# Attention mask written into the score banks by TensorE instead of added by VectorE, in a six-layer local-attention stack

## Chip, cores and metric

One core of one Trainium2 chip runs the whole kernel. The metric is the device time of one execution in microseconds, from launch to end. Times of parts come from one execution recorded by the hardware profiler.

## What is computed

`x` is (4, 512, 128). A front part (causal attention, cross attention over 77 context rows, two layer norms) is followed by six layers, each an attention layer and a gated feed-forward layer with a residual. The change lies in the attention layer, cut to what matters:

```python
qkv = shift_tokens(x) @ Wqkv[i]             # 128 -> 3 * 1024, 16 heads of 64
q, k = l2norm(q) * qs, l2norm(k) * ksc      # then rotary tables
# windows of 32 queries, each over its own and the previous 32 keys
sim = einsum('bhwie,bhwje->bhwij', bq, bk2) * QK_SCALE
sim = where(mask, -finfo.max, sim)          # mask: key after query, over 32 back, or padding
attn = softmax(sim, -1)
out = einsum('bhwij,bhwje->bhwie', attn, bv2)
```

The mask depends only on the place in the window and on whether the window is the first of its batch row.

## The kernel before

The six layers are in `stack`. The work is cut into 96 tiles of 128 tokens: four tiles (`GPB`) are a batch row, four rows (`BATCH`) a layer, 24 rows (`NIT`) in all. Each engine runs a function `body(it, j, t)` for t from below 0 to above 95; the orders in these bodies are written by hand, and engines meet only at semaphores (`s["..."]`). The pipeline spreads one tile over several bodies: in TensorE's body t stand, in this order, `attend(t - 4)` (attention times values, 128 small matmul records, L1182), the value projections of tile t-1 (two groups of three 512-column matmuls, L1100 to L1102), the first two projections of tile t, `transpose_k` (L1122), `out_proj` (L1195), half of `transpose_prob` (L1157), `scores(t - 2)` (L1144), the other half of `transpose_prob`, `transpose_x` (L1083), the other projections, `transpose_q` (L1112), and, spread over the four tiles of a row, the feed-forward matmuls of an earlier row (L1204, L1212 to L1214, and L1240 after the scores of the tile j = 1).

`scores(t)` waits until VectorE has read the score banks 4 and 5 of the tile before (`bank_turn(.., "dif", ..)`), then until ScalarE has copied q and k, and issues 64 small matmuls, each to its own 32 x 64 place (the trace shows two records for each). All are written with `start=True`: each overwrites its place. Both banks together are `both_scores`, 128 x 1024.

VectorE's body t: `square_sum` (L1538), `score_mask(t - 3)` (L1587, waits for the scores), `add_ffn` in the tile j = 2 (L1644, waits for L1240), `sin_part(t - 1, 1)` (L1531), `score_max` (L1593, waits for `masked`), `score_sub` (L1600, sets `dif`), then cosine and sine parts (L1520, L1531), sums, the inverse roots in nine short steps (L1558 to L1579), and `add_attention` (L1622, waits for `out_proj`). TensorE may write the next projection only when the sine part has read the bank (`ab`). `mask` is a constant of 128 x 2 x 128 f32 with 0 and -1e30, one half for the first tile of a batch row and one for the others; it is the same for all eight groups of 128 columns.

GpSimd does rotation sums, normalisations and the product of the feed-forward part; SyncE issues the DMAs.

Of the kernel before, what the change touches and what calls it, by code (L numbers as in the profile page):

```python
# [7 lines left out]
ALU = mybir.AluOpType  # L8
# [3 lines left out]
F32R = mybir.dt.float32r  # L12
I32 = mybir.dt.int32

P = 128
D = 128
BATCH, SEQ = 4, 512
GPB = SEQ // P
# [5 lines left out]
PAIRS = HEADS // 2  # L24
# [108 lines left out]
def bcast(ap, axis, n):  # L133

    u = ap.unsqueeze(axis)
    shape = list(u.shape)
    shape[axis] = n
    return u.broadcast_to(shape)
# [718 lines left out]
def stack(nc, part, a, k, out):  # L857
# [3 lines left out]
    banks, bank, stream, ident, mask, rot = (k[n] for n in ("banks", "bank", "stream", "ident", "mask", "rot"))  # L861
# [3 lines left out]
    def sb(name, shape, dt=F32):  # L865
        return part.enter_context(nc.sbuf_tensor(name, shape, dt))

    def sem(name):
        return part.enter_context(nc.semaphore(name))
# [29 lines left out]
    f_nT_lo = sb("f_nT_lo", [P, SEQ], F32R)  # L899
    f_v = sb("f_v", [P, 2, SEQ])  # L900
    f_h = sb("f_h", [P, 3, SEQ])
    st = sb("st", [P, GPB, 6])
    mv = sb("mv", [P, GPB, 2])
    root_w = bank[6][:, 0:0 + NROOT + GPB]
    root_t = bank[6][:, 128:128 + NROOT + GPB]
    both_scores = banks[:, 4 * 512:6 * 512]
# [3 lines left out]
    total = v_own[:, 0:2, :].rearrange("p a (b d) -> p (a b) d", d=D)  # L910

    names = dict(
        zeroed="edges_zeroed", wq_in="wq_in", wk_in="wk_in", wv_in="wv_in", wo_in="wo_in", wf_in="ffn_weights_in", w2_in="ffn_w2_in", ln_in="ffn_norm_weights_in",
        xs_r="xs_ready", xt_p="xT_made", xt_r="xT_ready", xlo="x_low_ready", proj0="even_projections_made", proj1="odd_projections_made", ab="cos_sin_ready",
        sqr="squares_ready", red="square_sums_ready", nr="norms_ready", root="root_steps", lnw="ffn_variance_ready",
        rotd="rotated", qn="q_normed", kn="k_normed", v_r="values_ready",
        qT_p="qT_made", kT_p="kT_made", qT_r="qT_ready", kT_r="kT_ready", sc="scores_made", masked="scores_masked",
        maxed="max_ready", dif="scores_less_max", ex="exp_ready", summed="prob_sums_made", ps="prob_sums_inverted",
        pn="prob_normed", pT_p="probT_made", pT_r="probT_ready", av="av_made", av_r="attT_ready",
        wo_p="attn_out_made", added="attn_added", fx="ffn_x_shifted_in", st="ffn_statistics_made", mv="ffn_moments_ready",  # L920
# [3 lines left out]
    s = {key: sem(name) for key, name in names.items()}  # L924

    def on(t):
        return 0 <= t < TILES
# [38 lines left out]
    def rounds(body):  # L966
        for it in range(-1, NIT + 3):
            for j in range(GPB):
                body(it, j, GPB * it + j)

    with nc.Block() as block:
# [96 lines left out]
        def _(pe):  # L1068
            turn = {0: (s["v_r"], 2 * TILES), 1: (s["v_r"], 2 * TILES)}

            def bank_turn(b, reader, value):

                if b in turn:
                    pe.wait_ge(*turn[b])
                turn[b] = (s[reader], value)
# [39 lines left out]
            def transpose_k(t, half):  # L1115
                if not on(t):
                    return
                bank_turn(2 + half, "kT_r", 2 * t + half + 1)
                pe.wait_ge(s["kn"], t + 1)
                for c in range(4):  # L1120
                    pair = 4 * half + c
                    last = pe.transpose(bank[2 + half][:, P * c:P * c + P], qk_c[:, t % 2, 1, P * pair:P * pair + P], ident[:, :])  # L1122
                last.then_inc(s["kT_p"], 1)

            def scores(t):

                if not on(t):
                    return
                bank_turn(4, "dif", t + 1)  # L1130
                bank_turn(5, "dif", t + 1)
                pe.wait_ge(s["qT_r"], 2 * t + 2)
                pe.wait_ge(s["kT_r"], 2 * t + 2)
                pe.nop(nofuse=True)
                j = t % GPB
                for c in range(4):
                    for half_w in range(2):
                        for par in range(2):
                            for wpar in range(2):
                                for hp in range(2):  # L1140
                                    pair, w = 2 * c + par, 2 * half_w + wpar
                                    r = slice(64 * hp, 64 * hp + 64)
                                    o = 64 * par + WIN * wpar
                                    last = pe.matmul(  # L1144
                                        bank[4 + hp][o:o + WIN, P * c + 64 * half_w:P * c + 64 * half_w + 64],
                                        qT[r, pair, WIN * w:WIN * w + WIN],
                                        kT[r, pair, P * j + WIN * w:P * j + WIN * w + 64],
                                        start=True, stop=True)
                last.then_inc(s["sc"], 1)

            def transpose_prob(t, half):
# [92 lines left out]
            def body(it, j, t):  # L1244
# [30 lines left out]
                    ffn_gate(it - 2, 0)  # L1275
                transpose_k(t - 1, 0)

            pe.wait_ge(s["zeroed"], 5)
            rounds(body)

        @block.scalar
        def _(act):
# [51 lines left out]
            def exponentials(t, half):  # L1334
                if not on(t):
                    return
                act.wait_ge(s["dif"], t + 1)
                need(act, s["pT_p"], 2 * t - 3 + half)
                act.activation(prob[:, t % 2, 512 * half:512 * half + 512], sdif[:, 512 * half:512 * half + 512],
                               ACT.Exp).then_inc(s["ex"], 1)  # L1340
# [44 lines left out]
            def body(it, j, t):  # L1385
# [30 lines left out]
                exponentials(t - 2, 0)  # L1416
                exponentials(t - 2, 1)

            act.wait_ge(s["zeroed"], 5)
            rounds(body)  # L1420

# [85 lines left out]
        def _(dve):  # L1507
# [26 lines left out]
            def square_sum(t, kind):  # L1534
                if not on(t):
                    return
                dve.wait_ge(s["sqr"], 4 * t + 2 * kind + 2)
                dve.tensor_reduce(ssq[:, t % 2, HEADS * kind:HEADS * (kind + 1)],  # L1538
                                  sq[:, :, :].rearrange("p n (h d) -> p (n h) d", d=DH), AX.X, ALU.add).then_inc(s["red"], 1)
# [39 lines left out]
                    ins = dve.scalar_tensor_tensor(out=y, in0=u, scalar=1.875, in1=y, op0=ALU.add, op1=ALU.mult)  # L1579
                ins.then_inc(s["nr" if n == CHAIN else "root"], 1)  # L1580

            def score_mask(t):
                if not on(t):
                    return
                dve.wait_ge(s["sc"], t + 1)
                x = both_scores.rearrange("p (c s) -> p c s", s=P)
                dve.tensor_tensor(x, x, bcast(mask[:, 1 if t % GPB == 0 else 0, :], 1, PAIRS), ALU.add).then_inc(s["masked"], 1)  # L1587

            def score_max(t):
                if not on(t):  # L1590
                    return
                dve.wait_ge(s["masked"], t + 1)
                dve.tensor_reduce(smax[:, :], both_scores.rearrange("p (c s) -> p c s", s=64), AX.X, ALU.max).then_inc(s["maxed"], 1)  # L1593

            def score_sub(t):
                if not on(t):
                    return
                dve.wait_ge(s["maxed"], t + 1)
                need(dve, s["ex"], 2 * t)
                dve.tensor_tensor(sdif[:, :].rearrange("p (c s) -> p c s", s=64), both_scores.rearrange("p (c s) -> p c s", s=64),  # L1600
                                  bcast(smax[:, :], 2, 64), ALU.subtract).then_inc(s["dif"], 1)
# [33 lines left out]
            def add_ffn(r):  # L1635
                if not row_on(r):
                    return
                rows_of = slice((r % BATCH) * GPB, (r % BATCH + 1) * GPB)
                if r == NIT - 1:
                    sum_rows()  # L1640
                dve.wait_ge(s["w2_p"], r + 1)
                x = stream[:, rows_of, :] if r < NIT - 1 else total[:, rows_of, :]
                b = bank[ffn_bank(r, "out")][:, :].rearrange("p (j d) -> p j d", d=D)
                dve.tensor_tensor(x, b, x, ALU.add).then_inc(s["fadd"], 1)  # L1644
# [11 lines left out]

            def body(it, j, t):
                square_sum(t - 1, 0)
                score_mask(t - 3)
                if j == 2:  # L1660
                    add_ffn(it - 3)
                sin_part(t - 1, 1)
                score_max(t - 3)
                score_sub(t - 3)
                cos_part(t - 1, 2)
                sin_part(t - 1, 2)
                cos_part(t - 1, 3)
                sin_part(t - 1, 3)
                square_sum(t - 1, 1)
                if j == 1:  # L1670
                    ffn_statistics(it - 2)
                prob_sum(t - 3)
                root_step(t - 1, 0)
                prob_inv(t - 3)
                root_step(t - 1, 1)
                root_step(t - 1, 2)
                root_step(t - 1, 3)
                root_step(t - 1, 4)
                root_step(t - 1, 5)
                root_step(t - 1, 6)  # L1680
                root_step(t - 1, 7)
                root_step(t - 1, 8)
                cos_part(t, 0)
                root_step(t - 1, 9)
                sin_part(t, 0)
                add_attention(t - 4)
                cos_part(t, 1)

            rounds(body)

# [27 lines left out]
```

## Time and profile before

| | |
|---|---|
| time, median of 3 runs | 1801.8 us (1794.27 to 1804.09) |
| profiled execution, first to last instruction | 1802.4 us |
| TensorE matmul busy | 1631.2 us, 91% |
| TensorE weight load busy | 1364.9 us, 76% |
| VectorE busy | 1537.9 us, 85% |
| ScalarE busy | 1189.2 us, 66% |
| GpSimd busy | 1361.9 us, 76% |
| mean granted TensorE clock | 0.954 of full speed |

Read the busy shares with care: matmuls are pipelined and their ends are modelled, so records of one engine overlap, and a busy share near 90% doesn't by itself say that an engine is the limit. Whether it is can be read from what it waits for. The profile gives no time for the profiled execution other than its span.

### The profile page before, as it was taken

Reading aid. Unit: us, or ns where it says so; the run is one execution under the profiler, and the core shown is the slowest. Engines: PE = TensorE matmul, PEld = TensorE weight load, DVE = VectorE, ACT = ScalarE, POOL = GpSimd, SP = SyncE. Lnnn points to the kernel's source line nnn. Section 1 sums busy time; section 2 is a strip of 40 time slices with the busy share of each in tenths; the row PEclk is TensorE's granted clock in tenths of the full one; section 3 lists DMA queues with packets and bytes.
Section 4 is the critical chain, followed back from the end, with each engine's and each line's share of the span. In section 5 each row is a group of like instructions: output and inputs, shape, how many; then the busy total and the mean of one; then the engine's idle time right before and its main releaser. Section 6 shows DMA issues by size and latency. Waiting matters only on the chain.

```text
span 1802.4 us, 77413 instructions
## 1 busy us (share of the span) xinstructions
PE 1631.2 (91%) x32727; PEld 1364.9 (76%) x32727; DVE 1537.9 (85%) x3223; ACT 1189.2 (66%) x2281; POOL 1361.9 (76%) x971
## 2 busy tenths in 40 slices
PE   6688869889899999999999999999999999999996
PEld 4445547778788888788888788887888887888875
DVE  6588679988888998889989899988899998899982
ACT  4455646666676676676668667766777775686763
POOL 4355557788778887778878788887888787788863
PEclk9789979999999999999999999999999999999998
DMA  3644211111311210312212121213112122111111
GB/s 103 257 157 171 77 43 47 44 41 35 102 41 47 60 44 26 108 44 53 55 41 84 53 53 43 61 35 102 41 47 61 44 84 61 41 39 49 40 44 53
DMA packets 81130, 118.48 MB, mean 66 GB/s; under 512 B 41691, under 2 KB 55188, under 8 KB 80660
## 3 DMA queue, kind: packets, MB, share of 16 engines
q1 hardware_dynamic: 80210, 113.27, 21.5%
q8 instruction: 262, 4.29, 1.0%
q14 instruction: 80, 0.66, 0.1%
q10 hardware_dynamic: 578, 0.26, 0.1%
HBM read 38.72 MB, written 21.32 MB: 33 GB/s over the span
## 4 chain that ended last, share of the span: by engine, by line
PE 75%; issue 5%; DVE 4%; POOL 1%; DMA 1%; ACT 0%; SPq 0%; DVEq 0%; ACTq 0%; POOLq 0%
PE banks L1182 10%; PE banks L1195 9%; PE banks L1100 9%; PE banks L1102 7%; PE banks L1101 7%; PE banks L1144 7%; PE banks L1157 5%; PE banks L1122 4%; PE banks L1112 4%; PE banks L1240 4%; PE banks L1212 2%; PE banks L1214 2%; PE banks L1213 2%; PE banks L1083 1%; DVE stream L1644 1%
## 5 line engine op out<-in xcount | busy, mean ns | idle before, releaser
L1436 POOL TENSOR_TENSOR qk_c<-qk_c,qk_s 128x1024 f32<-128x1024 f32 x192 | 459.1, 2391 | 174.8 <-DVE qk_s L1531 174.5
L1444 POOL TENSOR_TENSOR qk_c<-qk_c,nrm 128x1024 f32<-128x1024 f32 x192 | 362.4, 1903 | 60.6 <-DVE nrm L1579 60.6
L1520 DVE TENSOR_TENSOR qk_c<-banks,rot 128x512 f32<-128x512 f32 x384 | 261.9, 682 | 44.8 <-ACT sq L1307 44.0
L1100 PE MATMUL banks<-high,xT 128*128 128x512 f32 x576 | 277.4, 482 | 16.9 <-DVE qk_s L1531 10.7
L1347 ACT COPY pT<-banks 128x512 f32<-128x512 f32 x192 | 112.6, 587 | 226.6 <-PE banks L1157 226.6
L1531 DVE TENSOR_TENSOR qk_s<-banks,rot 128x512 f32<-128x512 f32 x384 | 261.8, 682 | 0.0
L1307 ACT ACTIVATE sq<-banks 128x512 f32<-128x512 f32 x384 | 237.2, 618 | 24.3 <-PE banks L1102 15.3
L1102 PE MATMUL banks<-high,xT 128*128 128x512 f32 x576 | 238.1, 413 | 0.7 <-issue 0.6
L1101 PE MATMUL banks<-low,xT 128*128 128x512 f32 x576 | 236.5, 411 | 0.6 <-issue 0.6
L1538 DVE TENSOR_REDUCE ssq<-sq 128x16 f32<-128x1024 f32 x192 | 232.5, 1211 | 0.0
L1182 PE MATMUL banks<-pT,v_own 64*64 64x32 f32 x6144 | 193.3, 220 | 22.7 <-issue 22.7
L1182 PE MATMUL banks<-pT,v_back 64*64 64x32 f32 x6144 | 193.4, 221 | 20.6 <-issue 20.5
L1452 POOL TENSOR_TENSOR prob<-prob,pinv 128x512 f32<-128x512 f32 x192 | 196.3, 1043 | 19.3 <-DVE pinv L1615 12.7
L1182 PEld LDWEIGHTS banks<-pT,v_back 64*64 64x64 f32 x6144 | 167.3, 135 | 39.0 <-issue 39.0
L1195 PEld LDWEIGHTS banks<-wo,attT 128*128 128x128 f32 x1536 | 185.8, 191 | 9.5 <-issue 1.3
L1195 PE MATMUL banks<-wo,attT 128*128 128x128 f32 x1536 | 187.0, 275 | 0.9 <-ACT f_v L1382 0.4
L1182 PEld LDWEIGHTS banks<-pT,v_own 64*64 64x64 f32 x6144 | 169.1, 136 | 23.8 <-issue 23.8
L1100 PEld LDWEIGHTS banks<-high,xT 128*128 128x128 f32 x576 | 114.6, 199 | 53.9 <-issue 19.9
L1144 PE MATMUL banks<-kT,qT 64*32 64x64 f32 x12288 | 143.8, 225 | 11.1 <-issue 11.1
L1354 ACT COPY attT<-banks 128x512 f32<-128x512 f32 x192 | 113.4, 592 | 58.2 <-PE banks L1182 57.7
L1144 PEld LDWEIGHTS banks<-kT,qT 64*32 64x32 f32 x12288 | 127.3, 105 | 28.5 <-issue 28.5
L1315 ACT COPY v_own<-banks 128x512 f32<-128x512 f32 x192 | 114.5, 596 | 35.5 <-PE banks L1102 32.9
(158 smaller groups left out, 3670.5 us busy)
## 6 DMA issues: line engine op xcount, KB each, us to landing
v_back<-v_own SPq DMA_DIRECT2D x96, 384.0 KB, 3.6
front_raw<-in_L_ffn_Wqkv_dram SPq DMA_DIRECT2D x18, 512.0 KB, 5.5
v_back<-v_own SPq DMA_DIRECT2D x72, 128.0 KB, 2.4
w_high<-high SPq DMA_DIRECT2D x15, 512.0 KB, 2.7
w_low<-low SPq DMA_DIRECT2D x15, 512.0 KB, 4.0
high<-w_high SPq DMA_DIRECT2D x15, 512.0 KB, 5.2
low<-w_low SPq DMA_DIRECT2D x15, 512.0 KB, 6.3
wo<-in_L_ffn_Wo_dram SPq DMA_DIRECT2D x6, 512.0 KB, 5.0
```

What stands on the lines that cost most here:

```text
L1100: pe.matmul(bank[n % 2][:, :], xT[:, 1, lo:lo + P], w_hi[:, col:col + 512], start=True, stop=False)
L1101: pe.matmul(bank[n % 2][:, :], xT[:, 0, lo:lo + P], w_lo[:, col:col + 512], start=False, stop=False)
L1102: pe.matmul(bank[n % 2][:, :], xT[:, 0, lo:lo + P], w_hi[:, col:col + 512], start=False, stop=True).then_inc(s[("proj0", "proj1")[n % 2]], 1)
L1144: last = pe.matmul(bank[4 + hp][o:o + WIN, P * c + 64 * half_w:P * c + 64 * half_w + 64], qT[r, pair, WIN * w:WIN * w + WIN], kT[r, pair, ...
L1182: last = pe.matmul(bank[to[half_w]][64 * hp:64 * hp + 64, 64 * pair + WIN * wpar:64 * pair + WIN * wpar + WIN], v, pT[r, 4 * hp + pair // ...
L1195: last = pe.matmul(bank[7][:, 0:D], attT[:, c, :], wo[:, t // (BATCH * GPB) % 2, c, :], start=(c == 0), stop=(c == PAIRS - 1))
L1307: act.activation(sq[:, n % 2, :], bank[n % 2][:, :], ACT.Square).then_inc(s["sqr"], 1)
L1436: pool.tensor_tensor(x, x, qk_s[:, kind, :], ALU.add).then_inc(s["rotd"], 1)
L1444: pool.tensor_tensor(x, x, bcast(nrm[:, t % 2, HEADS * kind:HEADS * (kind + 1)], 2, DH), ALU.mult).then_inc(s[("qn", "kn")[kind]], 1)
L1520: dve.tensor_tensor(qk_c[:, t % 2, kind, 512 * half:512 * half + 512].rearrange("p (h d) -> p h d", d=DH), bank[n % 2][:, :].rearrange("p ...
L1531: dve.tensor_tensor(dst[:, :, ::-1, :], b, bcast(table(t, 2 * kind + 1).rearrange("p (r d) -> p r d", r=2), 1, 8), ALU.mult).then_inc(s["a ...
L1538: dve.tensor_reduce(ssq[:, t % 2, HEADS * kind:HEADS * (kind + 1)], sq[:, :, :].rearrange("p n (h d) -> p (n h) d", d=DH), AX.X, ALU.add). ...
```

## The change

Two constants are added in SBUF, the identity and the mask rounded to fp32r, made once by ScalarE at the start of the stack. In each tile TensorE first multiplies identity and mask into banks 4 and 5 (one 512-column matmul for each, with the mask repeated four times by its access pattern, `start=True`), and the score matmuls now accumulate (`start=False`). `score_mask` and its semaphore are gone; `score_max` waits for the scores itself.

```diff
+    ident_r = sb("ident_r", [P, P], F32R)
+    mask_r = sb("mask_r", [P, 2, P], F32R)
...
                 bank_turn(4, "dif", t + 1)
                 bank_turn(5, "dif", t + 1)
+                kind = 1 if t % GPB == 0 else 0
+                for n in range(2):
+                    pe.matmul(bank[4 + n][:, :].rearrange("p (c s) -> p c s", s=P), ident_r[:, :],
+                              bcast(mask_r[:, kind, :], 1, 4), start=True, stop=False)
                 pe.wait_ge(s["qT_r"], 2 * t + 2)
                 pe.wait_ge(s["kT_r"], 2 * t + 2)
                 pe.nop(nofuse=True)
...
-                                        start=True, stop=True)
+                                        start=False, stop=(c == 3 and half_w == 1))
...
+            pe.wait_ge(s["mask_in"], 1)
             pe.wait_ge(s["zeroed"], 5)
...
+            act.copy(ident_r[:, :], ident[:, :])
+            act.copy(mask_r[:, :, :], mask[:, :, :]).then_inc(s["mask_in"], 1)
             act.wait_ge(s["zeroed"], 5)
...
-            def score_mask(t):
+            def score_max(t):
                 if not on(t):
                     return
                 dve.wait_ge(s["sc"], t + 1)
-                x = both_scores.rearrange("p (c s) -> p c s", s=P)
-                dve.tensor_tensor(x, x, bcast(mask[:, 1 if t % GPB == 0 else 0, :], 1, PAIRS), ALU.add).then_inc(s["masked"], 1)
-
-            def score_max(t):
-                if not on(t):
-                    return
-                dve.wait_ge(s["masked"], t + 1)
                 dve.tensor_reduce(smax[:, :], both_scores.rearrange("p (c s) -> p c s", s=64), AX.X, ALU.max).then_inc(s["maxed"], 1)
...
                 square_sum(t - 1, 0)
-                score_mask(t - 3)
                 if j == 2:
                     add_ffn(it - 3)
                 sin_part(t - 1, 1)
```

## Rows read from the trace of the kernel before

**Rows 1.** The page's chain that ended last, shares of the span by engine.

```profile
PE 75%; issue 5%; DVE 4%; POOL 1%; DMA 1%; ACT 0%; SPq 0%; DVEq 0%; ACTq 0%; POOLq 0%
```

**Rows 2.** Waits of TensorE's matmuls, 265 to 1770 us: total, times, longest.

```profile
PE banks L1182 <- issue: 43.2, 29, 3.9
PE banks L1144 <- issue: 10.5, 7, 1.9
PE banks L1240 <- issue: 6.6, 8, 1.7
PE banks L1100 <- DVE qk_s L1531: 6.1, 10, 2.2
```

**Rows 3.** Waits of its weight loads, the same stretch.

```profile
PEld banks L1083 <- DVE stream L1644: 12.0, 21, 0.6
PEld banks L1100 <- DVE qk_s L1531: 9.7, 12, 2.4
```

**Rows 4.** Waits of VectorE, 300 to 1750 us.

```profile
DVE stream L1622 <- PE banks L1195: 48.5, 68, 1.6
DVE qk_c L1520 <- ACT sq L1307: 33.3, 24, 3.4
DVE stream L1644 <- PE banks L1240: 29.9, 21, 3.0
DVE banks L1587 <- PE banks L1144: 4.6, 6, 1.6
```

**Rows 5.** Busy time in two windows: PE, PEld, DVE, ACT, POOL, clock, DMA share, GB/s.

```profile
300.00:1750.00 1450.00, 1371.29 (x30098) 1183.58 (x30101) 1302.12 (x2610) 1012.77 (x1952) 1182.46 (x816) 0.97 0.20 54
535.60:585.70 50.10, 46.49 (x999) 40.28 (x999) 43.60 (x89) 33.01 (x64) 40.13 (x29) 0.97 0.16 42
```

**Rows 6.** Groups by line: busy, mean ns of one, idle before.

```profile
L1587 DVE TENSOR_TENSOR banks<-banks,mask 128x1024 f32<-128x1024 f32 x96 | 117.5, 1224 | 8.1 <-PE banks L1144 8.1
L1100 PE MATMUL banks<-high,xT 128*128 128x512 f32 x576 | 277.4, 482 | 16.9 <-DVE qk_s L1531 10.7 <-issue 2.5 <-DMA low<-w_low 1.0
L1101 PE MATMUL banks<-low,xT 128*128 128x512 f32 x576 | 236.5, 411 | 0.6 <-issue 0.6
```

**Rows 7.** TensorE matmuls in order of time, 906 to 911 us.

```profile
906.09 0.48 PE L1100 MATMUL banks<-high,xT 128*128 128x512 f32 x1
906.41 0.39 PE L1101 MATMUL banks<-low,xT 128*128 128x512 f32 x1
906.63 0.39 PE L1102 MATMUL banks<-high,xT 128*128 128x512 f32 x1
906.87 1.95 PE L1195 MATMUL banks<-wo,attT 128*128 128x128 f32 x16
908.65 0.60 PE L1157 MATMUL banks<-ident,prob 128*128 128x128 f32 x4
909.18 1.48 PE L1144 MATMUL banks<-kT,qT 64*32 64x64 f32 x128
```

**Rows 8.** The chain in order of time, while the pipeline fills.

```profile
260.49 1.14 DVE banks L1587
...
274.21 1.14 DVE banks L1587
```

**Rows 9.** The same chain around one attend block.

```profile
914.85 1.87 PE banks L1182 x117
916.72 1.13 issue
917.85 0.42 PE banks L1182 x11
...
919.67 0.43 PE banks L1101
```

**Rows 10.** The page's instruction queue.

```profile
q8 instruction: 262, 4.29, 1.0%
```

More of the change, by code:

```diff
@@ L912, in stack @@
     names = dict(
-        zeroed="edges_zeroed", wq_in="wq_in", wk_in="wk_in", wv_in="wv_in", wo_in="wo_in", wf_in="ffn_weights_in", w2_in="ffn_w2_in", ln_in="ffn_norm_weights_in",
+        zeroed="edges_zeroed", mask_in="mask_rounded", wq_in="wq_in", wk_in="wk_in", wv_in="wv_in", wo_in="wo_in", wf_in="ffn_weights_in", w2_in="ffn_w2_in", ln_in="ffn_norm_weights_in",
         xs_r="xs_ready", xt_p="xT_made", xt_r="xT_ready", xlo="x_low_ready", proj0="even_projections_made", proj1="odd_projections_made", ab="cos_sin_ready",
@@ L916, in stack @@
         rotd="rotated", qn="q_normed", kn="k_normed", v_r="values_ready",
-        qT_p="qT_made", kT_p="kT_made", qT_r="qT_ready", kT_r="kT_ready", sc="scores_made", masked="scores_masked",
+        qT_p="qT_made", kT_p="kT_made", qT_r="qT_ready", kT_r="kT_ready", sc="scores_made",
         maxed="max_ready", dif="scores_less_max", ex="exp_ready", summed="prob_sums_made", ps="prob_sums_inverted",
```

## Prediction

> **What bounds the kernel now.** I read the chain first: it lies on TensorE for 75% of the span, on VectorE for 4% [rows 1]. By busy time alone this would be open, since in the steady part (300 to 1750 us) VectorE is busy for 1302 of 1450 us, 90% [rows 5]. So next I read who waits for whom, and the two engines aren't alike. VectorE waits for TensorE: 48.5 us for the output projection, 29.9 us for the feed-forward output, 4.6 us for scores, and 33.3 us for squares whose source is a projection, 116 us together [rows 4]. TensorE waits for VectorE hardly at all: its loads stand 9.7 us for a sine part and 12.0 us for `add_ffn` [rows 3]; for the matmuls the sine wait is 6.1 us [rows 2] and is the same wait. TensorE's largest idle time has no releaser: 43.2 + 10.5 + 6.6 = 60 us of "issue", 44 times, within attend, scores and feed-forward output [rows 2]. So the kernel is paced by what TensorE must issue, with VectorE close behind and with slack. A change that takes 117.5 us from VectorE [rows 6] and gives work to TensorE must be priced on TensorE.
>
> **Removed from VectorE.** 96 additions of 1.224 us are 117.5 us busy [rows 6]. Of these only what TensorE waits for can return:
>
> - Steady part: the 9.7 us in 12 waits of the projection loads for the sine part [rows 3]. The mean is 0.81 us, less than the 1.224 us that come off VectorE's path ahead of these sine parts, so I count all of it: -9.7. The waits behind `add_ffn` (12.0 us) stay: `score_mask` ran there while VectorE waited for the feed-forward output anyway, and that wait grows in its place.
> - Filling: twice the addition stands on the chain itself, 1.14 us each [rows 8]: -2.3.
> - The end: the last scores are followed by a feed-forward output, for which VectorE waits before it takes the maximum; the addition hides under that wait: 0.
>
> The wait for the scores moves from the addition to `score_max`, one sine part later. Behind it are queued the subtraction and the sine parts that free TensorE's banks. It was 4.6 us in 6 times with the earlier place [rows 4], so it costs nothing as long as TensorE's scores don't come later relative to VectorE than 0.6 us more, which is about what the two new matmuls take; any such wait is one of VectorE for TensorE, and then TensorE is the pace anyway.
>
> **Added to TensorE.** Two matmuls with 128 x 512 output per tile. The trace of before has no such pair, so I bound it. Busy time isn't the price, since successive matmuls overlap. From start to start, 512-column matmuls follow each other by 906.63 - 906.41 = 0.22 us, and the first after transposes takes 906.41 - 906.09 = 0.32 us to the next [rows 7]. Lower end: 2 x 0.22 = 0.44 us. Upper end, if nothing overlapped: 0.482 + 0.411 = 0.89 us [rows 6]. The small score matmuls start 909.18 - 908.65 = 0.53 us after the first of four transposes [rows 7], where four back to back take 0.44 (1.78 us for the 16 records of L1195 is 0.11 each, from 906.87 to 908.65); so the change to small tiles costs about 0.09 us, and after a longer matmul perhaps 0.1 more. That gives 0.32 + 0.22 to 0.32, less the 0.09 that is paid already: about 0.5 us. I take 0.51 us for 93 tiles (three fall into the filling, where TensorE waits anyway): +47. Ends: +41 and +83. No idle time before the scores hides it: the only thing in front of L1144 in the waits is "issue" [rows 2], none for q or k. The mask needs no wait of its own, since the banks' turn (`dif`) was waited for there already and was never the last releaser.
>
> The accumulating form costs nothing more: L1101 accumulates and L1100 starts a group, and behind other matmuls both stand 0.22 to 0.32 us apart [rows 7]. The two copies on ScalarE and TensorE's wait for them lie before the first tile, where all wait for GpSimd's zeroing: 0.
>
> **A second cost: instruction supply.** The "issue" stalls aren't random. The instruction queue moved 4.29 MB in 262 packets [rows 10], and TensorE has 2 x 32,727 matmuls and loads, so about 250 listed instructions, and some semaphore ones that aren't listed, to a packet. Between two stalls, 535.6 to 585.7 us, it ran 999 + 999 listed instructions [rows 5], 8 times 250. And a stall lies far into a block: after 117 of the 128 matmuls of attend [rows 9]. An attend block is 128 matmuls and 128 loads, as many instructions as a packet holds, so about one packet boundary falls into each; I read it as a stall where the block has consumed the packet quickly, which is when the boundary lies late. At present 29 attend blocks and 7 of scores stop, 44 stalls with the feed-forward ones.
>
> The Trainium skill, "Runtime: NRT & Kernel Launch", section "Instruction fetch mechanics", says that instructions come in blocks of 256 and that this fetching is hidden by the issue time of the instructions. The trace agrees with the block size (250 listed ones and a few unlisted) and not with the hiding (60 us of stalls in rows 2); by the page's rule this term would be 0, and the time 1802.4 + 47 - 12 = 1837 us.
>
> The change adds four instructions per tile, so the boundaries slide by 4 x 96 = 384 instructions over the run more than a packet holds, and pass through every position of a block. With positions spread evenly, and stops in about the last third of attend and the last fifth of scores, I'd expect some 34 and 17 stops in place of 29 and 7, and fewer at the feed-forward output: 10 more than now. At (43.2 + 10.5) / 36 = 1.5 us each: +15. Ends: 0 (the slower matmuls before the scores give the fetch more time), and +27 when each also brings a spell at half clock. Such spells follow the stalls: after the stop at 916.7 the matmuls run 0.43 us apart, twice 0.22 [rows 9], a granted clock of 1.2 in place of 2.4 GHz. The mean clock of 0.97 [rows 5] is some 43 us in 1450, 1.2 us for each of the 36 stops, 12 us for ten.
>
> **Sum.** 1802.4 + 47 - 9.7 - 2.3 + 15 = 1852 us. The profiled span is within 0.6 us of the median, 1801.8, so no correction.
>
> **Rivals.**
>
> 1. The stalls don't grow and the matmuls are cheap: 1802.4 + 41 - 12 = 1831 to 1837 us. Speaks for it: 36 stops may be as good as any phase gives. Against: the present phase repeats after two rows (2 x 4 tiles), so it samples few positions.
> 2. The matmuls cost their whole busy time, since the 512-column ones can't overlap the switch to the small tiles: +83 and more stalls, 1802.4 + 83 - 12 + 15 = 1888 us. Against: the same engine overlaps them with transposes and with L1195 [rows 7].
> 3. VectorE is the bound in truth, and TensorE's order only hides it: then TensorE has room for the two matmuls, and up to 117.5 us come back, limited by what is left on TensorE. For: 90% busy. Against: 116 us of waits for TensorE. To win, VectorE must cause more than 47 us of TensorE's delay; its visible waits are 9.7 + 12.0 us, so this decides only if a further 26 us are hidden in waits that pass through ScalarE or GpSimd. If these were 50 us, 1802.4 + 47 - 72 = 1777 us.
> 4. Clock gives it back: dense matmuls in each tile keep the clock high through the spells. At most 43 us come back [rows 5]: 1802.4 + 47 - 12 - 43 = 1794 us, faster by 0.4%. The spells follow attend, not scores, so I don't expect it; a third of it, with the rest of the sum unchanged, gives a result within 2% of now.
>
> **Numbers.** My forecast, 1840 to 1870 us: 0.58. Rival 1: 0.22. Rival 2 and dearer: 0.10. Rival 3: 0.03. Rival 4 and mixtures ending near before: 0.07. The likeliest is 1852 us. The range takes in rival 1 and half of the way to rival 2: 1826 to 1880 us, leaving 1 to 2 in 10 out. A measurement of this kernel can tell about 0.5%, 9 us. Faster by more than that: 0.03. Within it: 0.04. Slower: 0.93.
>
> **What would show it.** In the profile after: two 128 x 512 matmuls before L1144's, some 0.2 and 0.3 us apart in starts, so that the scores start about 1.04 us after the first transpose in place of 0.53; the projections' waits for the sine part near 0; VectorE's waits for TensorE up, from 116 us to about 116 + 112 + 47; more "issue" stops in L1182 and above all in L1144. The forecast is wrong if TensorE's stream was held by VectorE through a third engine (then its bodies get shorter elsewhere), if the mask matmuls run in several passes, or if the stops change in number the other way.

## The result and the profile after

The changed kernel is slower: ratio 1.0133, 95% interval [1.0099, 1.0166], which is 24 us (18 to 30 us) on 1802.9 us, the median before. One of its four executions took 8423 us at a granted clock of 0.169 and is left out of the ratio; the other three took 1815.6, 1820.9 and 1825.5 us, so their median is 1820.9 us (1823.2 us, which the expectations below start from, is the median of all four). By the medians alone the change costs 18 us. The way was forecast, the size was not: 1852 us was predicted, with a range from 1826 us.

The profiled execution is the fastest of the three, 1813.8 us from first to last instruction, so the traces of before and after differ by 11 us only. What they show of single waits and distances holds; the sum of a few microseconds is taken from the timed runs.

Busy times of the changed kernel, from the page:

```profile
PE 1655.4 (91%) x32919; PEld 1381.6 (76%) x32919; DVE 1443.1 (80%) x3127; ACT 1184.9 (65%) x2283; POOL 1365.4 (75%) x971
```

VectorE's 96 additions of 1.22 us are gone (its busy time fell by 95 us, since records overlap a little), and TensorE got 192 matmuls. The chain that ended last, by engine, answers to [rows 1]:

```profile
PE 76%; issue 4%; DVE 3%; DMA 3%; POOL 1%; ACT 1%; SPq 1%; ACTq 0%; DVEq 0%; POOLq 0%
```

It is still TensorE's. Its waits from 265 to 1770 us, matmuls first, then weight loads (releaser, total, times, longest), answer to [rows 2, 3]; attend is now L1188, scores L1150, the projections L1102 to L1104:

```profile
PE banks L1188 <- issue: 39.1, 30, 5.2
PE banks L1102 <- DMA low<-w_low: 9.6, 7, 2.4
PE banks L1150 <- issue: 1.9, 6, 0.6
```

```profile
PEld banks L1102 <- issue: 15.2, 31, 1.3
PEld banks L1085 <- DVE stream L1646: 12.2, 21, 0.6
PEld banks L1102 <- DMA low<-w_low: 11.3, 7, 2.5
```

The wait of the projections for the sine part, 9.7 us before, is gone from the list. The stops inside scores fell from 10.5 to 1.9 us, where I had expected more; those of the feed-forward output (6.6 us before in this stretch) are gone too. The waits for `add_ffn` stand, as forecast. New is a wait of 9.6 us for weights at the layer changes: before, TensorE stood in a supply stop of 2.6 to 3.9 us near each layer change, which probably hid that wait.

VectorE waits more for TensorE, 300 to 1750 us, against [rows 4]:

```profile
DVE stream L1646 <- PE banks L1246: 66.7, 21, 3.8
DVE stream L1624 <- PE banks L1201: 64.2, 81, 1.5
DVE qk_c L1529 <- ACT sq L1314: 51.7, 55, 3.3
```

The four waits of [rows 4] went from 116 to 186 us (that for the scores is 2.9 us), and all of VectorE's waits in this stretch sum to 218 us. I had forecast about 275 us.

Now the matmuls in order of time around one group of scores:

```profile
1574.06 0.60 PE L1163 MATMUL banks<-ident,prob 128*128 128x128 f32 x4
1574.42 0.71 PE L1136 MATMUL banks<-mask_r,ident_r 128*128 128x512 f32 x2
1575.06 1.17 PE L1150 MATMUL banks<-kT,qT 64*32 64x64 f32 x98
```

From the first transpose to the first score matmul it is 1575.06 - 1574.06 = 1.00 us; it was 0.53 us [rows 7]. The pair costs 0.47 us per tile (0.51 forecast), although the two records are 437 ns long each. Over all 95 tiles behind the first, the distance from the last transpose to the first score matmul sums to 19.3 us before and 63.7 us after, again 0.47 us per tile.

### The profile page after: what moved, and what is told of

Its sections match the earlier page's. It is cut to its first block, busy times and chain, and to the rows that moved or that the text cites. A ratio compares the mean times of both kernels' runs of the same rounds, so it can differ in the third digit from the quotient of the medians.

```text
span 1813.8 us, 77703 instructions
## 1 busy us (share of the span) xinstructions
PE 1655.4 (91%) x32919; PEld 1381.6 (76%) x32919; DVE 1443.1 (80%) x3127; ACT 1184.9 (65%) x2283; POOL 1365.4 (75%) x971
## 4 chain that ended last, share of the span: by engine, by line
PE 76%; issue 4%; DVE 3%; DMA 3%; POOL 1%; ACT 1%; SPq 1%; ACTq 0%; DVEq 0%; POOLq 0%
PE banks L1188 10%; PE banks L1201 9%; PE banks L1102 9%; PE banks L1150 7%; PE banks L1104 7%; PE banks L1103 7%; PE banks L1163 5%; PE banks L1124 4%; PE banks L1114 4%; PE banks L1246 4%; DMA low<-w_low 2%; PE banks L1136 2%; PE banks L1218 2%; PE banks L1220 2%; PE banks L1219 2%
## 5 line engine op out<-in xcount | busy, mean ns | idle before, releaser
L1102 PE MATMUL banks<-high,xT 128*128 128x512 f32 x576 | 272.7, 473 | 19.7 <-DMA low<-w_low 9.6
L1104 PE MATMUL banks<-high,xT 128*128 128x512 f32 x576 | 234.4, 407 | 0.2 <-issue 0.2
L1188 PE MATMUL banks<-pT,v_back 64*64 64x32 f32 x6144 | 195.1, 221 | 23.0 <-issue 22.9
L1188 PE MATMUL banks<-pT,v_own 64*64 64x32 f32 x6144 | 194.4, 220 | 18.1 <-issue 18.0
L1188 PEld LDWEIGHTS banks<-pT,v_back 64*64 64x64 f32 x6144 | 168.8, 135 | 41.2 <-issue 41.2
L1188 PEld LDWEIGHTS banks<-pT,v_own 64*64 64x64 f32 x6144 | 170.1, 136 | 18.6 <-issue 18.6
L1150 PEld LDWEIGHTS banks<-kT,qT 64*32 64x32 f32 x12288 | 127.6, 105 | 39.8 <-issue 39.5
L1102 PEld LDWEIGHTS banks<-high,xT 128*128 128x128 f32 x576 | 112.7, 196 | 48.0 <-issue 15.3
L1150 PE MATMUL banks<-kT,qT 64*32 64x64 f32 x12288 | 145.5, 225 | 2.4 <-issue 1.9
```

The source lines that it names most:

```text
L1102: pe.matmul(bank[n % 2][:, :], xT[:, 1, lo:lo + P], w_hi[:, col:col + 512], start=True, stop=False)
L1104: pe.matmul(bank[n % 2][:, :], xT[:, 0, lo:lo + P], w_hi[:, col:col + 512], start=False, stop=True).then_inc(s[("proj0", "proj1")[n % 2]], 1)
L1150: last = pe.matmul(bank[4 + hp][o:o + WIN, P * c + 64 * half_w:P * c + 64 * half_w + 64], qT[r, pair, WIN * w:WIN * w + WIN], kT[r, pair, ...
L1188: last = pe.matmul(bank[to[half_w]][64 * hp:64 * hp + 64, 64 * pair + WIN * wpar:64 * pair + WIN * wpar + WIN], v, pT[r, 4 * hp + pair // ...
```

## Experiments

Each time stands beside runs of the kernel before on the same chip, whose median was 1798.5 to 1801.6 us in the later series. Differences to the changed kernel go across series and rest on its three times, so they are good to some 5 us only. A "stop" is a wait of TensorE that the profile puts down to "issue". Waits are for 265 to 1770 us of the run unless said otherwise.

**e1: VectorE's relief alone.** The mask is left out of the computation altogether.

```diff
-                for n in range(2):
-                    pe.matmul(bank[4 + n][...], ident_r[:, :], bcast(mask_r[:, kind, :], 1, 4), start=True, stop=False)
...
-                                        start=False, stop=(c == 3 and half_w == 1))
+                                        start=True, stop=True)
```

> VectorE's relief alone: the changed kernel without its two mask matmuls per tile, the scores overwrite as before, and nothing adds the mask (the softmax runs unmasked, so this leaves the mask out of the computation). Theory A (TensorE paces; VectorE's addition cost only what TensorE visibly waited for, about 10 us of sine waits and 2 to 4 us of filling): 1802.9 - 12 = 1791 us, range 1780 to 1800, with the stops inside the scores back at 5 to 9 of 1.0 to 1.9 us, as before. Rival B (the relief was worth much more through other engines, which is why the change cost 20 us and not 45): 1765 to 1778 us.

1777.0 us, ratio 0.985 [0.9799, 0.9901]: 24.6 us faster by the medians (18 to 36 us by the interval), twice theory A and within rival B. Its waits, matmuls and then loads:

```profile
PE banks L1184 <- issue: 40.8, 28, 4.2
PE banks L1146 <- issue: 6.9, 7, 1.2
PE banks L1102 <- issue: 3.7, 4, 1.5
```

```profile
PEld banks L1184 <- issue: 60.0, 123, 4.3
PEld banks L1146 <- issue: 23.8, 102, 1.4
PEld banks L1102 <- issue: 15.2, 31, 1.7
```

The matmuls and the loads on TensorE are the same as in the kernel before, and scores stop as often (7 times) and at the same matmuls of the same tiles, but for 6.9 us in place of 10.5. So the same instruction stream, with VectorE less loaded, stops for less long. That is a way of gaining that no row with VectorE's name shows.

A fixed window cuts the two runs at different places of their work, so I also compared the same stretch of work, from the first score matmul to the last one of attend:

```profile
257.70:1767.00 1509.30, 1421.24 (x31277) 1224.76 (x31277) 1349.24 (x2694) 1047.58 (x2017) 1221.13 (x843) 0.97 0.20 53
259.70:1740.50 1480.80, 1404.80 (x31277) 1220.48 (x31277) 1246.80 (x2598) 1043.20 (x2017) 1219.32 (x843) 0.98 0.20 54
```

It is 28.5 us shorter in e1. Summing the distances from each matmul's start to the next one's start, by what the next one is, shows where:

| next matmul | before, us | e1, us |
|---|---|---|
| projections | 408.2 | 396.8 |
| feed-forward output | 71.2 | 64.2 |
| scores | 152.9 | 149.5 |
| attend | 249.7 | 246.8 |
| transposes of the probabilities | 95.5 | 93.2 |
| all others | 531.7 | 530.1 |

**e2: TensorE's added work alone.** VectorE's addition is put back into the changed kernel; the mask is added twice.

```diff
+            def score_mask(t):
+                ...
+                dve.tensor_tensor(x, x, bcast(mask[...], 1, PAIRS), ALU.add).then_inc(s["masked"], 1)
...
                 square_sum(t - 1, 0)
+                score_mask(t - 3)
```

> TensorE's added work alone: the changed kernel with VectorE's addition put back as well, so that the mask is added twice and VectorE is as loaded as before. Theory A: slower than the changed kernel by the relief only, 1823 + 12 = 1835 us (1826 to 1845), and the stops inside scores stay below 3 us in total, since it is the mask matmuls' time that removed them. Rival B: 1803 + 45 and more, 1848 to 1860 us.

1847.6 us, ratio 1.0254 [1.0186, 1.0323]. Against the kernel before that is 46.0 us; against the changed kernel 22 us by the ratios and 27 us by the medians. Within that the two effects add up: 1801.6 + 46.0 - 24.6 = 1823.0 us, 2 us above the changed kernel's 1820.9 us. Theory A's second claim fell as well: the stops inside scores are back, 12.0 us in 17 times, with the mask matmuls in place:

```profile
PE banks L1188 <- issue: 45.7, 34, 4.2
PE banks L1150 <- issue: 12.0, 17, 1.5
```

The number of stops is the one that I had forecast for the change, 34 in attend and 17 in scores. Their time is not: those in scores last 0.7 us on average where I had reckoned 1.5 us for each, and those of the feed-forward output are nearly gone (1.2 us in place of 6.6). From the first scores to the last attend the three kinds sum to 61 us in e2, against 60 before.

**e3: four more instructions per tile without their time.** Two matmuls of 32 columns, overwritten by the scores, are added to the kernel before, in place of the two of 512; VectorE adds the mask.

```diff
+                kind = 1 if t % GPB == 0 else 0
+                for n in range(2):
+                    pe.matmul(bank[4 + n][:, 0:32], ident_r[:, :], mask_r[:, kind, 0:32], start=True, stop=True)
```

> The four added instructions per tile without their time: VectorE adds the mask as before, and in place of the two mask matmuls of 512 columns stand two of 32 columns, whose output the scores overwrite. If a stop depends on where the packet boundary falls in the block (my theory), the sliding boundaries bring 15 to 20 stops inside scores in place of 7, some 20 to 30 us in total, and about 35 in attend; the matmuls themselves cost 0.1 to 0.2 us per tile, 10 to 19 us; sum 1803 + 14 + 15 = about 1832 us (1822 to 1845). If the stops in scores vanished from the changed kernel because of the shifted positions and not because of the 0.48 us of slower instructions ahead of them, they stay away here too (below 3 us), and the time is 1805 to 1815 us.

1824.8 us, ratio 1.0124 [1.007, 1.0178]. Slower by 23 us for 192 tiny matmuls, within what the position theory expected. The matmuls themselves put 12 us between transposes and scores (0.13 us per tile); the waits show a further part:

```profile
PE banks L1187 <- issue: 44.3, 34, 4.1
PE banks L1149 <- issue: 17.8, 21, 1.8
PE banks L1102 <- DMA low<-w_low: 9.1, 7, 2.3
```

Scores stop 21 times for 17.8 us (7 for 10.5 before): sliding the packet boundaries through the blocks does bring the stops I had forecast. In the changed kernel, with the same number of instructions, they are nearly absent. One tile shows closely what differs; these are e3, e2 and the changed kernel at the same tile and the same place in the stream (after 101 loads):

```profile
1584.50 2.04 POOL L1460 TENSOR_TENSOR prob<-prob,pinv 128x512 f32<-128x512 f32 x2
1585.69 0.63 PE L1162 MATMUL banks<-ident,prob 128*128 128x128 f32 x4
...
1589.24 0.44 PE L1149 MATMUL banks<-kT,qT 64*32 64x64 f32 x27 [1.66 <-issue]
```

```profile
1605.07 2.04 POOL L1461 TENSOR_TENSOR prob<-prob,pinv 128x512 f32<-128x512 f32 x2
1606.26 0.63 PE L1163 MATMUL banks<-ident,prob 128*128 128x128 f32 x4
...
1609.81 0.44 PE L1150 MATMUL banks<-kT,qT 64*32 64x64 f32 x27 [1.32 <-issue]
```

```profile
1572.60 1.04 POOL L1461 TENSOR_TENSOR prob<-prob,pinv 128x512 f32<-128x512 f32 x1
...
1574.06 0.60 PE L1163 MATMUL banks<-ident,prob 128*128 128x128 f32 x4
...
1575.06 1.04 PEld L1150 LDWEIGHTS banks<-kT,qT 64*32 64x32 f32 x101 [0.36 <-issue]
...
1576.34 0.28 PEld L1150 LDWEIGHTS banks<-kT,qT 64*32 64x32 f32 x27 [0.24 <-issue]
```

GpSimd normalises the probabilities in two halves of 1.04 us. In e3 and e2 the first half is done at 1585.54 and 1606.11, and its transposes start 0.15 us later: they went as soon as they could. In the changed kernel it is done at 1572.64 (the row shown is the second half) and the transposes start 1.42 us later. The stop that follows inside scores is 1.66 us (e3), 1.32 us (e2: 0.34 us less, and its mask matmuls take 0.34 us longer than the tiny ones), and in the changed kernel the stop is lost in the loads' 0.24 us. So at this tile the greater part of what removed the stop is not the mask matmuls' time but that the probabilities came 1.3 us earlier, which is about the addition's 1.22 us.

Other tiles bear this out, with exceptions. "Lead" is the time from the end of GpSimd's first half to the start of its transposes, which stand right in front of the scores; tiles are counted from 0, and a "stop" is a wait of the matmuls:

| tile of the scores | lead in e2, us | stop in e2, us | lead in the changed kernel, us | stop there, us |
|---|---|---|---|---|
| 11 | 0.15 | 1.32 | 1.42 | none |
| 39 | 0.14 | 1.52 | 1.42 | none |
| 75 | 0.15 | 1.51 | 1.40 | 0.56 |
| 48 | 1.28 | 0.34 | 1.23 | 0.23 |
| 56 | 1.29 | 0.71 | 1.28 | 0.44 |

In the first three the lead grew and the stop shrank by 1 us or more; in the four tiles where the lead stayed (12 and 92 are the others) it shrank by 0 to 0.3 us. The kernel before and e1 go the same way: in tile 2 the lead is 0.80 us in both and the stop 1.04 and 1.09 us, in tile 27 the lead goes from 0.14 to 1.10 us and the stop from 1.93 to 0.72 us.
**e4: attend cut in two in the changed kernel.**

```diff
-                attend(t - 4)
+                attend(t - 4, 0)
                 project(t - 1, 4)
+                attend(t - 4, 1)
                 project(t - 1, 5)
...
-                store_att(t - 4, 0)
                 store_values(t - 1, 0)
+                store_att(t - 4, 0)
                 store_att(t - 4, 1)
```

> The changed kernel with attend cut in two halves of 64 matmul records, with the first value projection (three 512-column matmuls, 0.8 us) between them, and ScalarE's copies in the order values, attention, attention, values. If the stops in attend come because 256 instructions are used up in too short a time, slow matmuls in their midst take away most or part of the 41 us of stops in attend and some of the half-clock spells: 1823 - 25 = 1798 us, range 1780 to 1812. If the stops have another cause (data, or a fixed cost per packet), they stay at 40 us and the time is 1820 to 1835 us.

1813.9 us, ratio to before 1.0064 [1.0036, 1.0093], 7 to 12 us less than the changed kernel (medians, ratios) and above the upper end expected. The stops did fall, from 39.1 to 14.5 us; 5.6 us of that became more waiting for weights; the rest of the difference probably lies in the switches between small and full matmuls, which I didn't price and no run isolates.

```profile
PE banks L1102 <- DMA low<-w_low: 15.2, 8, 3.2
PE banks L1193 <- issue: 14.5, 20, 4.2
```

**e5: VectorE's addition twice** in the kernel before (`score_max` waits for the second).

```diff
+                dve.wait_ge(s["masked"], 2 * t + 1)
+                dve.tensor_tensor(x, x, bcast(mask[...], 1, PAIRS), ALU.add).then_inc(s["masked"], 1)
```

> VectorE's load raised by the same amount instead of lowered: the kernel before with its addition of the mask done twice (1.22 us more per tile). Removing the addition gave 24.6 us, although TensorE's visible waits for VectorE were some 12 us. If the value of VectorE's time is proportional, one more addition costs 25 us: 1827 us. If VectorE turns into the bound once its slack is gone (it was busy for 90% of the steady part; 1.22 us of 15.7 us more per tile makes 98%), it costs 60 to 110 us: 1860 to 1910 us. My theory, that the price lies in how early the normalised probabilities reach TensorE, expects the steep case, about 1870 us, with more waits of TensorE for the sine part and for the probabilities.

1854.0 us, ratio 1.0299 [1.0279, 1.0319]: +54 us, steeper than the 25 us of proportion and just below the range of the steep case. The waits for the sine part, 6.1 us before, are now TensorE's largest, and the supply stops in attend shrink under them (265 to 1750 us):

```profile
PE banks L1100 <- DVE qk_s L1531: 69.3, 81, 2.3
PE banks L1182 <- issue: 17.0, 20, 2.5
```

**e11: half of VectorE's addition** (bank 4 alone, the mask left out for the other heads).

```diff
-                x = both_scores.rearrange("p (c s) -> p c s", s=P)
+                x = bank[4][:, :].rearrange("p (c s) -> p c s", s=P)
```

> Half of VectorE's relief: the kernel before with the mask added to bank 4 alone (128 x 512, about 0.65 us in place of 1.22), the heads in bank 5 left unmasked, so this leaves half of the mask out of the computation. The whole relief gave 24.6 us, one addition more cost 52 us. If the price of VectorE's time is a threshold that is already passed (all of the relief comes from the waits that were visible, mean 0.8 us), half the time returns most of the gain: 1799 - 18 = 1781 us. If it falls evenly, 1799 - 12 = 1787 us. Since the answer to more load is steeper, I expect the first half to be worth more than the second: 1780 to 1786 us.

1783.5 us, ratio 0.9912 [0.9885, 0.9939], about -16 us. The addition took 0.69 us here in place of 1.22, so 0.53 us of relief. With e1 and e5: adding 1.22 us per tile costs 54 us, taking away 0.53 gives 16, taking away the other 0.69 gives 9 more. That adding costs more than taking away gives is clear of the intervals (50 to 57 us against 18 to 36). That the first half of the relief is worth more than the second is not: by proportion e11 would gain 11 us, and its interval is 11 to 21 us.

**e6: the sum of the probabilities earlier on VectorE**, same work, kernel before.

```diff
+                prob_sum(t - 3)
                 square_sum(t - 1, 1)
+                prob_inv(t - 3)
                 if j == 1:
                     ffn_statistics(it - 2)
-                prob_sum(t - 3)
                 root_step(t - 1, 0)
-                prob_inv(t - 3)
```

> Same work, another order: the kernel before with VectorE's sum of the probabilities and its reciprocal placed ahead of the second sum of squares (and of the feed-forward statistics), so that the normalised probabilities come about 1.2 us earlier and the inverse norms later. If TensorE's stops inside scores shrink because the semaphore ahead of them is set earlier (lead theory), they fall from 10.5 us to 7 us or less at unchanged packet positions, and the time falls by 4 to 12 us, to 1790 to 1798 us, unless the later inverse norms cost as much. If the relief worked by VectorE's load alone, the stops stay at 10 us and the time at 1800 to 1806 us.

1799.1 us, ratio 1.0002 [0.998, 1.0024]: nothing, and the stops inside scores unchanged:

```profile
PE banks L1144 <- issue: 10.7, 7, 1.9
```

This run doesn't tell the theories apart as meant, since GpSimd does the normalisation in its own order, behind a rotation of 2.4 us that still waits for the same sine part; the probabilities didn't come earlier where it mattered: at the scores of tiles 11, 19 and 27, where the longest stops lie, the lead is 0.32, 0.14 and 0.14 us, as before.

**e7: scores ahead of the first transposes of the probabilities**, kernel before.

```diff
-                transpose_prob(t - 3, 0)
                 scores(t - 2)
+                transpose_prob(t - 3, 0)
```

> Same work, another order on TensorE: the kernel before with scores put ahead of the first half of transpose_prob. The scores then don't stand behind the wait for the normalised probabilities, and these have 1.4 us more time. Lead theory: the stops inside scores fall below 5 us, the visible waits for probabilities stay 0; 1803 - 8 = 1794 us (1785 to 1800). Against it: the block of scores now follows the output projection (0.11 us per instruction pair) in place of the transposes, and if the stops depend on the packet position alone, they stay at 10 us and the time is 1800 to 1806 us.

1793.4 us, ratio 0.9973 [0.9958, 0.9988]. The time went down by 5 us, and the stops inside the scores from 10.5 to 6.8 us (5 times); below 5 us was expected.

```profile
PE banks L1144 <- issue: 6.8, 5, 1.6
PE banks L1157 <- issue: 2.0, 2, 1.2
```

This looks like the lead theory's direction, but the places of the stops say otherwise. Before, the seven lay at matmuls 99 to 127 of their blocks, counted from 0. Here the block starts earlier in the stream, so each lies four or five matmuls later: five are still inside, as long together as the same five before (6.8 us), and the two of tiles 19 and 27, at 125 and 127 before (1.9 us each), now fall in the transposes behind (L1157, 1.2 and 0.7 us). So e7 shows that position sets where a stop falls, and doesn't speak for the lead.

**e8: attend cut in two, kernel before**, the edit of e4.

> The kernel before (mask on VectorE) with attend cut in two around the first value projection, as it was done to the changed kernel, where this gave 9 us (stops in attend from 39 to 14 us, partly returned in waits for weights and for the switch between small and full matmuls). Supply theory: the same here, 1802 - 9 = 1793 us (1783 to 1800). If the cut helped only because VectorE had slack there, it gives nothing or costs here: 1800 to 1815 us, since the first sine part after attend is needed 1 us earlier.

1789.1 us, ratio 0.9942 [0.9919, 0.9964], as expected. The stops in attend are no longer among the nine largest waits, but most of them turned into waits that were behind them:

```profile
PE banks L1100 <- DVE qk_s L1538: 28.7, 69, 2.2
PE banks L1100 <- DMA low<-w_low: 14.4, 6, 3.1
PE banks L1144 <- issue: 8.5, 6, 2.1
```

**e9: the mask matmuls in the midst of attend**, half a tile early, changed kernel; `score_bias` holds the bank turns and the two mask matmuls.

```diff
-                attend(t - 4)
+                attend(t - 4, 0)
+                score_bias(t - 2)
+                attend(t - 4, 1)
```

> The changed kernel with its two mask matmuls moved into the midst of attend (after 64 of its 128 matmul records), half a tile ahead of the scores; same matmuls, same VectorE work. If slow matmuls ahead of and inside a run of small ones stretch the supply of instructions, the stops in attend fall from 39 us (30 times) to 20 to 30 us and those in scores return from 1.3 to 5 to 12 us; the switch back to small matmuls costs about 0.1 us per tile more: sum 1823 - 12 + 7 + 9 = 1827 us (1812 to 1835). If the place doesn't matter for the stops (their number and size stay 30 and 39 us in attend), 1823 + 9 = 1832 us or more. Above 1840 us would say that the banks aren't free so early and TensorE waits for the subtraction.

1817.0 us, ratio to before 1.0099 [1.0069, 1.0129]. Same work, another place: the stops in attend halve (39.1 to 20.3 us), those in scores come back.

```profile
PE banks L1197 <- issue: 20.3, 24, 3.3
PE banks L1144 <- issue: 9.1, 16, 1.0
```

The total against the changed kernel, 4 to 6 us less, is too near the spread of its three runs (1815.6 to 1825.5 us) to be called a gain.

**e10: the edits of e7 and e8 together**, mask on VectorE as before.

> The two reorderings that gave something, together, on the kernel before: attend cut around the first value projection (gave 0.6%) and scores ahead of the first transposes of the probabilities (gave 0.3%). If they act on different stops (attend and scores) they add up: 1799 x 0.9942 x 0.9973 = 1784 us (1778 to 1790). If both live from the same slack of VectorE, whose sine part is now waited for by 29 us, the second gives nothing: 1788 to 1793 us.

1779.7 us, ratio 0.9889 [0.9863, 0.9915], 19 us faster than the kernel before and some 41 to 44 us faster than the changed one. It is the best version with the whole computation in it. Its mask is where it was.

## Why the prediction went wrong

**The bound: right.** TensorE paces the kernel; its added work came back in full, and of VectorE's 117.5 us of relief 24.6 us. VectorE is close behind, though: as much work more on it costs 54 us (e5).

**The price of the two matmuls: right.** 47 us forecast, 46.0 us between the kernel before and e2, 44 us between e1 and the changed kernel by the medians (51 us by the ratios, whose intervals are wide), and 44.4 us from the distances in the trace, 0.47 us per tile. They can be told from 0.89 us per tile (rival 2) by that distance alone.

**The relief of VectorE: the step that failed first.** "Of these only what TensorE waits for can return" gave -9.7 - 2.3 = -12 us; it was -24.6 us (e1), and between e2 and the changed kernel -22 to -27 us. The two terms themselves were nearly right: the loads' wait for the sine part fell by 6 us in e1, from 9.7 to 3.5, and to nothing after 265 us in the changed kernel, and the first four score blocks, where the pipeline fills, came 2.2 us closer together. What was missing is outside them. Of the 28.5 us that e1 gains from the first scores to the last attend, only 11 us are matmul waits that the profile lists (85 to 74 us), and of these 5 us are stops at the feed-forward output, 3.6 in scores and 2.4 in attend. Another part is the clock: its mean in this stretch is 0.974 before and 0.979 in e1, so the time lost to half clock (one minus the mean, times the length) falls from 39.3 to 30.7 us, at most 8.6 us of gain. The page's mean over the whole run, 0.954 for both, hides this, because the part ahead of the stretch ran at 0.86 before and 0.84 in e1. The remaining 9 us lie in distances between starts that the profile lists as no wait, above all in front of the projections, whose loads waited 4.7 us less for "issue". What held TensorE there stays open. Rival 3 had the mechanism, waits that don't carry VectorE's name, with 26 us hidden as the least that would decide; about 13 us were.

**Instruction supply: the mechanism right, the term mis-sized.** I expected +15 us from boundaries that slide into the late part of the blocks: 10 more stops of 1.5 us. With VectorE loaded as before (e2), the stops came in the number forecast, but the added ones are short, those of the feed-forward output went, and the sum of the three kinds stayed (60 us before, 61 in e2): the term is about 0, not +15. In the changed kernel the same instruction positions stop for 43 us only, because VectorE's relief shortens them; that is part of the 24.6 us and must not be counted twice. I took position as the only cause. The lead of the semaphore ahead of the block bears on it too (e2 against the changed kernel at the same tile: 1.32 us against less than 0.25), and the change itself gave that lead; no run moves the lead alone. Both failed steps have the same root: I treated what VectorE does for TensorE and what the instruction queue does as separate terms, and they interact.

**The clock.** The mean granted clock rose from 0.954 to 0.963 in the profiled pair; from the first scores to the last attend the time lost to half clock fell from 39 to 29 us. So rival 4 held in part, with 10 us of its 43, and some of the gain of fewer stops is counted there. The three executions after go 1813.8, 1819.1 and 1823.7 us of span with a clock of 0.963, 0.959 and 0.956: the spread between runs and the clock move together. Which drives which isn't shown.

**Sum.** 1802.4 + 46 - 24.6 = 1823.8 us with the two measured terms, against 1820.9 us measured (1802.9 + 24 = 1827 us by the ratio). The forecast's 1852 us was too high by 13 us of relief and 15 us of supply. The range began at 1826 us because rival 1 kept the relief at 12 us; a relief anywhere between the visible waits and the whole 117.5 us should have opened it downwards.

**The page's rule.** By the rule of the Trainium skill, "Runtime: NRT & Kernel Launch", section "Instruction fetch mechanics" (fetching is hidden, term 0), the sum was 1837 us. That is nearer than mine, but not for its reason: the supply isn't hidden in this kernel, since 60 us of stops were there before and e4, e8 and e9 move them about by changing what stands in and before the blocks.

## To carry to other kernels

Where one engine paces and another has little slack, take the waits in the profile as a lower bound of what relief is worth: here it was worth twice as much, in stops, clock and small distances that carry no name. Price the relief by an experiment that simply leaves the work out (e1) before building the replacement, and compare it with the added work on the pacing engine, which start-to-start distances gave well. Compare the same stretch of work and not the same window of time. Where a profile shows stops late in long runs of very small matmuls, try large matmuls in their midst: attend cut in two gave 0.6% here (e8), and with scores moved as well 1.1% (e10).

## What was not expected of the hardware

- Two matmuls of 32 columns in each tile, 192 in all, cost 23 us, half as much as two of 512 columns with VectorE equally loaded (46 us). Their records are 262 ns long against 437 ns. Of the 23 us, 12 are the added distance in front of the scores and 7 added stops in scores (10.5 to 17.8 us).
- The length of a supply stop goes with how early the last semaphore before the block was free: at one and the same place 1.3 to 1.7 us at a lead of 0.15 us, and nothing that the matmuls show at 1.42 us.
- The longest stops lie at the layer changes. Of the 29 in attend before, five lasted 2.6 to 3.9 us, 16.5 of the 43.2 us, in tiles 13, 29, 45, 61 and 77, one layer apart.
- The longest stop after is 5.2 us, in attend. The matmuls behind it run 0.43 us apart, the clock of 1.2 GHz, as after the stop in [rows 9]. The chain in order of time:

```profile
703.77 1.88 PE banks L1188 x118
705.64 5.24 issue
710.88 0.63 PE banks L1188 x10
...
712.24 0.43 PE banks L1103
712.66 0.43 PE banks L1104
```
